# Causal masks of the scores moved from the end of stage one into its loop on GpSimd, in an attention and feed-forward kernel

## Chip, cores and metric

One Trainium2 chip, one core, one launch. The metric is the device time of the launch in microseconds (us); three runs of the kernel before gave 493.30, 492.79 and 493.47, median 493.3.

## What is computed

16 sequences of 256 rows and 256 columns, four heads of 64. The layer is an mLSTM-like cross attention without softmax, and then a quantized feed-forward part. Cut to what matters:

```python
qh = heads(_layernorm(x)); kh = vh = heads(ctx)
log_fg_mat = where(lower_triangle, cs - cs.T, -inf)      # cs: cumulated log forget gates
log_D = log_fg_mat + ig.T
D = exp(log_D - max(log_D, -1))
C = (qh @ kh.T) / sqrt(64) * D
normalizer = maximum(abs(sum(C, -1)), exp(-max_log_D))
h = C / (normalizer + 1e-6) @ vh
x = x + norm_per_head(h) * outnorm_scale
x = x + ffn(_layernorm(x))                               # 16-bit activations, 4-bit weights
```

The mask is the lower triangle of `where`: a key may count only for queries at or behind it. The kernel sets the scores above the diagonal to 0 by GpSimd's `affine_select`, before they are multiplied with the decays.

## The kernel before, in words

The work is written engine by engine, each engine with its own program in order, tied together by semaphores. There are five stages; the change and the prediction touch the first two and the seam to the third.

**Stage one, a loop over 16 batches.** VectorE's step b has the BN statistics of batch b (`stats`, L1089, and `stats_join`, L1097), then the normalisation of batch b - 1 (`norm_q`, L1106, two instructions of 128x256). GpSimd's `rstd1` stands between them: it adds the epsilon (L517) and takes the power of -1/2 (L520), so its result has one step of time. From batch 4 on each step also dequantizes one twelfth of the feed-forward weights: block maximum L1133 first, then the statistics, the block scale L1128, its reciprocal L1139, the rounding L1141, after that `norm_q`, and L1144 last. TensorE transposes the normalised batch (L869) and computes its scores (L908), ScalarE evacuates the queries (L633) and the scores (L653, two key halves per batch, each raising `scores_evac`) from PSUM to SBUF. So the scores of a batch reach SBUF some steps after its statistics.

**Masks.** When its loop is over, GpSimd waits for the two small constants and masks all 16 batches, two instructions per batch (L529): of each score half the four 128x128 blocks on the diagonal, 512 columns. Each raises `masked`.

**The seam.** Meanwhile VectorE computes the gate logarithms (L1188 to L1209, with ScalarE's exponential and logarithm and TensorE's cumulated sums), and splits the nine parts of the scaled weights into two 16-bit halves: TensorE transposes a part (L922), ScalarE scales it (L672, two buffers), VectorE casts it (L1181) and subtracts (L1183). These are `split_weights(0)` to `(8)`: 0 to 2 write `wg_area`, 3 to 5 `wu_parts`, 6 to 8 `wd_parts`. Split 0 stands ahead of the logarithm's rest (L1197), split 1 behind the running maximum (L1204), the others after L1209. SP stores the running maximum (L430) and loads it back spread over partitions (L437).

**Stage three, again a loop over batches.** ScalarE's exponentials of the decays (L705, L713) stand behind the last L672 in its program; VectorE multiplies them with the scores (`products`, L1253, which waits for `masked`), TensorE forms the weighted sums (L973, L976). GpSimd first writes the ones of `v_aug` (L534) and copies means (L543, which needs the gates' floor and the loaded values).

Then come the projections, the gate chain, the products and the down projection; the change has no instruction there.

`over_batches` writes four steps out and runs the others as a loop with a register; `lagging(part, lag, ...)` runs a part for the batch `lag` steps behind.

Of the kernel before, what the change touches and what calls it, by code (L numbers as in the profile page):

```python
# [30 lines left out]
BATCH = 16  # L31
# [7 lines left out]
UNROLL = 4  # L39
# [15 lines left out]
STRIPS = 3 * FF * HID // (P * HID)  # L55
W_PARTS = BATCH - UNROLL
W_LAG = UNROLL
W_PART = STRIPS * HID // W_PARTS
QMAX16 = 2.0 ** 15 - 1.0
QMAX4 = 7.0  # L60
# [7 lines left out]
def bass_xattn_ffn(nc, x, ctx_nat, ctx_t, gate_w, gate_b, norm_scale, w_gate, w_up, w_down, out):  # L68
# [5 lines left out]
    with es:  # L74
# [3 lines left out]
        def sem(name):  # L78
            return es.enter_context(nc.semaphore(name))
# [7 lines left out]
        def at(off, n):  # L87
            return arena[:, off:off + n]
# [52 lines left out]
        gate_w_mat = at(A_TMP + 4096, 2 * KT * GPAD).rearrange("p (k g) -> p k g", g=GPAD)  # L141
        w_int = at(A_TMP + 5376, W_PART // 2).bitcast(I16)
        block_max = at(A_TMP + 5568, STRIPS * HID // BLOCK)
        block_s, block_inv = [at(A_TMP + 5712 + i * W_PART // BLOCK, W_PART // BLOCK) for i in range(2)]
        w_tmp = [at(A_TMP + 6144 + i * 512, 512) for i in range(2)]
# [43 lines left out]
        consts_loaded = sem("consts_loaded")  # L189
# [133 lines left out]
        def apart(eng, count):  # L323

            if not isinstance(count, int):
                eng.sem_inc(passed, 1)

        def over_batches(eng, steps, tail=0, groups=1):


            for b in range(groups * UNROLL):
                steps(b, b % UNROLL)
            with eng.Fori(groups, BATCH // UNROLL) as it:
                for u in range(UNROLL):
                    steps(it * UNROLL + u, u)
            for b in range(BATCH, BATCH + tail):
                steps(b, b % UNROLL)

        def lagging(part, lag, b, u):
            n = b - lag  # L340
            if isinstance(b, int) and not 0 <= n < BATCH:
                return
            part(n, (u - lag) % UNROLL)
# [21 lines left out]
        def scores_of(n, off, size):  # L365
            o = n * SCORES + off
            return at(o, size) if isinstance(n, int) else at_dyn(o, size)
# [130 lines left out]
        def _(pool):  # L498
# [14 lines left out]
            def rstd1(n, v):  # L513
                s = v % 2
                pool.wait_ge(stats_done, n + 1)
                apart(pool, n + 1)
                pool.tensor_scalar(rstd[:, s, :, :], mean_var[:, s, :, 1:2], LN_EPS, None, ALU.add).then_inc(rstd_eps, 1)  # L517
                pool.wait_ge(rstd_eps, n + 1)
                apart(pool, n + 1)
                pool.tensor_tensor(rstd[:, s, :, 0], rstd[:, s, :, 0], minus_half[:, 0:HALVES], ALU.pow).then_inc(rstd_ready, 1)  # L520

            over_batches(pool, lambda b, u: lagging(rstd1, 0, b, u))
            pool.wait_ge(consts_loaded, 32)

            for n in range(BATCH):
                for half in range(HALVES):
                    block = scores_of(n, half * NH * SEQ, NH * (SEQ, P)[half]).rearrange("p (q s) -> p q s", q=NH)[:, :, 0:P]
                    pool.wait_ge(scores_evac, n * 2 + (half + 1))
                    pool.affine_select(out=block, in_=block, compare_op=ALU.is_ge, fill=0.0, base=0,  # L529
                                       pattern=[[0, NH], [1, P]], channel_multiplier=-1).then_inc(masked, 1)  # L530
            pool.wait_ge(gates_evac, GROUPS)
            pool.wait_ge(scores_ready, 2 * BATCH)
            for i in range(2):
# [529 lines left out]
        def _(dve):  # L1063
# [46 lines left out]
            def step1(b, u):  # L1110
                lagging(stats, 0, b, u)
                lagging(stats_join, 0, b, u)
                lagging(norm_q, 1, b, u)


            def part_of(t, off, size):
                return at_dyn(off + t * size, size)

            def blocks(t):
                return t.rearrange("p (b k) -> p b k", k=BLOCK)  # L1120

            def of_blocks(t):
                return t.unsqueeze(2).broadcast_to([P, W_PART // BLOCK, BLOCK])

            def block_scales(t):
                bm = part_of(t, A_TMP + 5568, W_PART // BLOCK)
                dve.wait_ge(w_step, t * 3 + 1)
                dve.tensor_scalar(block_s, bm, 1.0 / QMAX4, TINY, ALU.mult, ALU.max).then_inc(w_step, 1)  # L1128

            def step_with_weights(b, u):  # L1130
                t = b - W_LAG
                w = part_of(t, A_W, W_PART)
                dve.tensor_reduce(part_of(t, A_TMP + 5568, W_PART // BLOCK), blocks(w), AX.X, ALU.max,  # L1133
                                  apply_absolute_value=True).then_inc(w_step, 1)
                lagging(stats, 0, b, u)
                block_scales(t)
                lagging(stats_join, 0, b, u)
                dve.wait_ge(w_step, t * 3 + 2)
                dve.reciprocal(block_inv, block_s).then_inc(w_step, 1)  # L1139
                dve.wait_ge(w_step, t * 3 + 3)  # L1140
                dve.tensor_tensor(blocks(w_int), blocks(w), of_blocks(block_inv), ALU.mult).then_inc(w_rounded, 1)  # L1141
                lagging(norm_q, 1, b, u)
                dve.wait_ge(w_rounded, t + 1)
                dve.tensor_tensor(blocks(w), blocks(w_int), of_blocks(block_s), ALU.mult).then_inc(w_dq, 1)  # L1144

            for b in range(W_LAG):
                step1(b, b % UNROLL)
                if b == 1:
                    gate_weights()
            dve.wait_ge(w_loaded[0], 16)  # L1150
            for b in range(W_LAG, 2 * UNROLL):
                step_with_weights(b, b % UNROLL)
# [452 lines left out]
```

## Time and profile before

| | |
|---|---|
| median of 3 runs | 493.3 us (492.79 to 493.47) |
| profiled execution | 492.73 us, its span 491.0 us |
| busy, share of the span | TensorE 359.2 us (73%), VectorE 382.2 (78%), ScalarE 304.0 (62%), GpSimd 225.7 (46%) |
| stage one | from the start to about 52 us |
| masks L529 | x32, 22.6 us busy, 51.2 to 73.8 us |
| gate logarithms and weight splits | 59.4 to 78.0 us |
| first product of stage three L1253 | 78.28 us |

The shares are means over stages with different limits: in the first 52 us VectorE is nearly always busy, in the seam engines wait for one another, and later stages have limits of their own. So what the change does is read from these two stages and not from the shares. Times of rows are in microseconds from the start of the span. In the rows DVE is VectorE, ACT ScalarE, PE TensorE, POOL GpSimd and SPq the DMA queue of SP.

### The profile page before, as it was taken

To read this page: it belongs to the slowest core of one execution; us is meant where nothing else is said; L and a number is where in the kernel's file an instruction comes from. 1 tells how busy PE (TensorE), PEld (TensorE's weight loads), DVE (VectorE), ACT (ScalarE), POOL (GpSimd) and SP (SyncE) were. 2 spreads that over 40 slices of the span, in tenths; PEclk is the share of its full clock that TensorE was granted. 3 is DMA by queue.
4 is the path that set the end of the run, shared out by engine and by line. 5 is a ranking of instruction groups with operands and counts; after the bars stand their busy time and mean duration, and the time that the engine had idled before them with its cause. 6 is when DMAs were issued, how large, how long until landed. Compare 5 with 4: busy or idle time off the path is not lost.

```text
span 491.0 us, 7246 instructions
## 1 busy us (share of the span) xinstructions
PE 359.2 (73%) x2108; PEld 250.5 (51%) x2108; DVE 382.2 (78%) x698; ACT 304.0 (62%) x445; POOL 225.7 (46%) x193
## 2 busy tenths in 40 slices
PE   2987966989889896269999999999200000699997
PEld 1765645978788785124444443333000000488886
DVE  5999587799999998836665479999988888666651
ACT  2776636656766764435455399999849995624220
POOL 4433990687787786300000057777748775000000
PEclk9999965555555555579999999999755555599999
DMA  8860072354345421100000014330604200224332
GB/s 323 341 228 1 3 177 85 116 141 155 112 119 172 129 84 44 43 0 0 0 0 0 1 80 177 128 129 1 252 4 156 100 1 3 82 97 163 125 131 85
DMA packets 27654, 48.98 MB, mean 100 GB/s; under 512 B 17968, under 2 KB 19696, under 8 KB 26096
## 3 DMA queue, kind: packets, MB, share of 16 engines
q1 hardware_dynamic: 27632, 48.73, 28.6%
q8 instruction: 9, 0.15, 0.1%
q14 instruction: 13, 0.11, 0.1%
HBM read 33.98 MB, written 14.75 MB: 99 GB/s over the span
## 4 chain that ended last, share of the span: by engine, by line
PE 32%; DVE 32%; ACT 15%; issue 11%; POOL 5%; DMA 1%; DVEq 1%; SPq 0%; ACTq 0%; POOLq 0%
PE psum L1009 15%; PE psum L1042 13%; POOL head_gain L556 5%; ACT arena L797 5%; DVE arena L1253 4%; ACT arena L823 4%; DVE umax L1407 4%; DVE gsmax L1432 3%; DVE sumsq L1258 2%; DVE wg_area L1437 2%; DVE xmax L1305 2%; DVE floor_n L1238 2%; ACT arena L802 2%; PE psum L908 1%; ACT wg_area L809 1%
## 5 line engine op out<-in xcount | busy, mean ns | idle before, releaser
L601 POOL TENSOR_TENSOR arena<-arena,wg_area 128x1024 int32 x24 | 56.8, 2367 | 99.9 <-DVE wg_area L1437 99.9
L973 PE MATMUL psum<-arena 128*128 128x66 f32 x256 | 71.6, 427 | 7.8 <-DVE arena L1253 4.4
L973 PEld LDWEIGHTS psum<-arena 128*128 128x128 f32 x256 | 62.6, 328 | 15.1 <-DVE arena L1253 9.1
L1042 PE MATMUL psum<-wd_parts,arena 128*128 128x256 f16 x576 | 65.9, 279 | 4.4 <-DVE arena L1550 4.4
L1009 PE MATMUL psum<-arena,wu_parts 128*128 (+1 forms) x288 | 65.9, 380 | 4.3 <-ACT arena L794 3.5
L1009 PE MATMUL psum<-arena,wg_area 128*128 (+1 forms) x288 | 63.7, 385 | 3.3 <-DVE arena L1392 3.3
L1042 PEld LDWEIGHTS psum<-wd_parts,arena 128*128 128x128 f16 x576 | 57.6, 100 | 12.7 <-issue 4.7
L860 PE MATMUL psum<-ident,red 128*128 128x128 f32 x6 | 2.5, 410 | 70.6 <-DVE red L1370 54.0
L1400 DVE TENSOR_REDUCE gmax<-arena (+1 forms) x24 | 29.3, 1220 | 27.0 <-ACT arena L781 27.0
L1009 PEld LDWEIGHTS psum<-arena,wu_parts 128*128 128x128 f16 x288 | 27.0, 98 | 42.6 <-ACT arena L794 9.2
L1009 PEld LDWEIGHTS psum<-arena,wg_area 128*128 128x128 f16 x288 | 28.4, 99 | 38.4 <-issue 5.5
L781 ACT ACTIVATE arena<-psum 128x1024 f32 (+1 forms) x24 | 24.6, 1024 | 32.7 <-PE psum L1009 32.7
L848 ACT ACTIVATE arena<-arena,sc 128x1536 int16<-128x1536 int32 x15 | 22.9, 1568 | 33.9 <-DVE arena L1550 28.0
L614 POOL TENSOR_TENSOR arena<-arena 128x1024 int32<-128x1024 int32 (+1 forms) x15 | 35.6, 2389 | 15.5 <-ACT arena L797 9.5
L735 ACT ACTIVATE arena<-arena,shift,rstd 128x256 f32<-128x256 f32 (+1 forms) x32 | 17.5, 592 | 39.5 <-DVE shift L1299 39.5
L556 POOL TENSOR_TENSOR head_gain<-head_var,minus_half 128x8 f32<-128x8 f32 x16 | 27.1, 1694 | 29.8 <-DVE head_var L1264 29.8
L976 PE MATMUL psum<-arena 128*128 128x66 f32 x128 | 40.6, 421 | 0.0
L1253 DVE SCALAR_TENSOR_TENSOR arena<-arena 128x1024 f32<-128x1024 f32 (+1 forms) x32 | 38.9, 1221 | 1.8 <-ACT arena L705 1.8
L1559 DVE SCALAR_TENSOR_TENSOR arena<-psum,sc,arena 128x256 f32<-128x256 f32 x32 | 15.3, 482 | 29.3 <-PE psum L1042 28.6
L860 PEld LDWEIGHTS psum<-ident,red 128*128 128x128 f32 x6 | 1.0, 166 | 72.6 <-issue 58.3
L976 PEld LDWEIGHTS psum<-arena 128*128 128x128 f32 x128 | 35.0, 333 | 0.0
L797 ACT ACTIVATE arena<-arena,sc 128x1024 int32<-128x1024 f32 (+1 forms) x24 | 27.0, 1133 | 8.4 <-DVE sc L1467 8.4
(146 smaller groups left out, 796.4 us busy)
## 6 DMA issues: line engine op xcount, KB each, us to landing
arena<-running_max SPq DMA_DIRECT2D x16, 512.0 KB, 3.9
up_spill<-arena SPq DMA_DIRECT2D x4, 1536.0 KB, 5.1
arena<-up_spill SPq DMA_DIRECT2D x4, 1536.0 KB, 6.5
arena<-x SPq DMA_DIRECT2D x8, 512.0 KB, 6.3
arena<-ctx_t SPq DMA_DIRECT2D x4, 1024.0 KB, 7.2
arena<-ctx_nat SPq DMA_DIRECT2D x16, 256.0 KB, 4.9
x_spill<-arena SPq DMA_DIRECT2D x8, 512.0 KB, 2.7
arena<-x_spill SPq DMA_DIRECT2D x8, 512.0 KB, 4.2
```

The source lines that it names most:

```text
L556: pool.tensor_tensor(head_gain[:, s, :], head_var[:, s, :], minus_half[:, :], ALU.pow).then_inc(gain_ready, 1)
L601: pool.tensor_tensor(int_pair(c, j), int_pair(c, j), sigq[j], ALU.mult).then_inc(gs_ready, 1)
L614: pool.tensor_tensor(int_pair(up_slot, j), int_pair(gate_slot, j), int_pair(up_slot, j), ALU.mult).then_inc(o_rest, 1)
L781: act.activation(slot_pair(slot, j), bank_pair[j], ACT.Copy).then_inc(evac_sem, 1)
L797: act.activation(int_pair(slot, j), slot_pair(slot, j), ACT.Copy, scale=col(INV_U)).then_inc(uq_ready, 1)
L848: act.activation(o_int[j], at(O_SLOTS[k] * SLOT + j * SLOT // 2, SLOT // 2).bitcast(I32), ACT.Copy, scale=col(INV_O)).then_inc(oi_ready, 1)
L973: last = pe.matmul(o, decay[s][:, place(h) * SEQ + half * P:place(h) * SEQ + (half + 1) * P], v_aug[v // PAIR][:, v % PAIR, 0, h, :], star ...
L976: last = pe.matmul(o, decay[s][:, NH * SEQ + place(h) * P:NH * SEQ + (place(h) + 1) * P], v_aug[v // PAIR][:, v % PAIR, 1, h, :], start=Fa ...
L1009: last = pe.matmul(bank[ft][:, :], parts[:, wp, k, ft * P:(ft + 1) * P], chunk_xq(c, xp, k), start=(n == 0 and k == 0), stop=(n == 2 and k ...
L1042: last = pe.matmul(bank[t][:, 0:HID], o_parts[v][:, o:o + P], wd_parts[:, wp, k, :], start=(q == 0 and k == 0), stop=(q == 2 and k == FT - 1))
L1253: dve.scalar_tensor_tensor(part, part, 1.0, scores_of(n, off, size), ALU.min, ALU.mult).then_inc(c_ready, 1)
L1400: dve.tensor_reduce(dst, slot_pair(slot_of(c), j), AX.X, ALU.max, apply_absolute_value=True).then_inc(done, 1)
```

## The change

`rstd1` keeps its two instructions. The loop on GpSimd is written out for all 16 batches, and from batch 3 on the masks of the batch three before follow each rstd; the masks of batches 13 to 15 come after the loop, and the wait for the constants after them.

```diff
+MASK_LAG = 3
...
-            over_batches(pool, lambda b, u: lagging(rstd1, 0, b, u))
-            pool.wait_ge(consts_loaded, 32)
-
-            for n in range(BATCH):
+            def mask(n):
                 for half in range(HALVES):
                     block = scores_of(n, half * NH * SEQ, NH * (SEQ, P)[half]).rearrange("p (q s) -> p q s", q=NH)[:, :, 0:P]
                     pool.wait_ge(scores_evac, n * 2 + (half + 1))
                     pool.affine_select(out=block, in_=block, compare_op=ALU.is_ge, fill=0.0, base=0,
                                        pattern=[[0, NH], [1, P]], channel_multiplier=-1).then_inc(masked, 1)
+
+            for b in range(BATCH):
+                rstd1(b, b % UNROLL)
+                if b >= MASK_LAG:
+                    mask(b - MASK_LAG)
+            for n in range(BATCH - MASK_LAG, BATCH):
+                mask(n)
+            pool.wait_ge(consts_loaded, 32)
             pool.wait_ge(gates_evac, GROUPS)
```

GpSimd's program around the rstd of batches 3 and 4, before:

```order
L517 TENSOR_SCALAR rstd<-mean_var 128x2 [waits stats_done]
L520 TENSOR_TENSOR rstd<-rstd,minus_half 128x2 [waits rstd_eps]
L333 UNCONDITIONAL_BRANCH
L333 ISA
L517 TENSOR_SCALAR rstd<-mean_var 128x2 [waits stats_done]
L520 TENSOR_TENSOR rstd<-rstd,minus_half 128x2 [waits rstd_eps]
L515 REGISTER_ALU
```

and in the changed kernel, where all lines behind the new constant and the moved block have other numbers (L518 and L521 are L517 and L520 of before, L527 is L529):

```order
L518 TENSOR_SCALAR rstd<-mean_var 128x2 [waits stats_done]
L521 TENSOR_TENSOR rstd<-rstd,minus_half 128x2 [waits rstd_eps]
L527 AFFINE_SELECT arena<-arena 128x4x128 [waits scores_evac]
L527 AFFINE_SELECT arena<-arena 128x512 [waits scores_evac]
L518 TENSOR_SCALAR rstd<-mean_var 128x2 [waits stats_done]
L521 TENSOR_TENSOR rstd<-rstd,minus_half 128x2 [waits rstd_eps]
```

Between the rstd of one batch and that of the next there are now two masks, each with its own wait for ScalarE's evacuation of the scores of three batches before; the loop's branch and register instructions are gone.

The end of GpSimd's part in stage one, in the changed kernel, with the rstd of batch 15 ahead and the ones of `v_aug` (L534 before, L540 now) behind:

```order
L518 TENSOR_SCALAR rstd<-mean_var 128x2 [waits stats_done]
L521 TENSOR_TENSOR rstd<-rstd,minus_half 128x2 [waits rstd_eps]
L527 AFFINE_SELECT arena<-arena 128x4x128 [waits scores_evac]
L527 AFFINE_SELECT arena<-arena 128x512 [waits scores_evac]
L527 AFFINE_SELECT arena<-arena 128x4x128 [waits scores_evac]
L527 AFFINE_SELECT arena<-arena 128x512 [waits scores_evac]
L527 AFFINE_SELECT arena<-arena 128x4x128 [waits scores_evac]
L527 AFFINE_SELECT arena<-arena 128x512 [waits scores_evac]
L527 AFFINE_SELECT arena<-arena 128x4x128 [waits scores_evac]
L527 AFFINE_SELECT arena<-arena 128x512 [waits scores_evac]
L540 MEMSET arena 128x16 [waits scores_ready,gates_evac,consts_loaded]
```

Eight masks (batches 12 to 15) stand there where all 32 stood, and the wait for the constants has moved from the first mask to the memset. The programs of the other engines are the same.

## Rows read from the trace of the kernel before

**Rows 1.** Windows of 10 us: busy time (instructions) by engine, granted clock, DMA share, GB/s.

```profile
40.00:50.00 10.00, 7.93 (x90) 5.92 (x92) 9.66 (x34) 6.08 (x11) 3.87 (x7) 1.00 0.01 2
```

**Rows 2.** Timeline of VectorE: start us, us, engine, line, op, tiles, count.

```profile
47.91 0.54 DVE L1133 TENSOR_REDUCE arena<-arena  x1
...
49.03 0.15 DVE L1128 TENSOR_SCALAR arena<-arena 128x12 f32 x1
...
49.67 0.56 DVE L1141 TENSOR_TENSOR arena<-arena 128x384 int16<-128x384 f32 x1
50.15 0.73 DVE L1106 TENSOR_SCALAR arena<-arena,mean_var,rstd 128x256 f32 x2
50.79 0.55 DVE L1144 TENSOR_TENSOR arena<-arena 128x384 int16 x1
51.26 1.37 DVE L1106 TENSOR_SCALAR arena<-arena,mean_var,rstd 128x256 f32<-128x256 f32 x2
52.55 0.29 DVE L1162 TENSOR_REDUCE red<-arena 128x1 f32<-128x144 f32 x1
```

**Rows 3.** Timeline of GpSimd at the end of stage one, in brackets its idle time.

```profile
49.72 0.59 POOL L517 TENSOR_SCALAR rstd<-mean_var 128x2 f32<-128x2 f32 x1 [1.86 <-DVE mean_var L1097]
50.49 0.71 POOL L520 TENSOR_TENSOR rstd<-rstd,minus_half 128x2 f32<-128x2 f32 x1 [0.18 <-POOL rstd L517]
51.17 22.63 POOL L529 TENSOR_SCALAR_AFFINE_SELECT arena<-arena 128x512 f32<-128x512 f32 x32
```

**Rows 4.** Instructions of L1181 and L1183: count, ns min/median/max, first and last start.

```profile
L1181 DVE CAST wg_area<-arena x3: 395/655/850, 60.9 to 68.0; 128x512 f16<-128x512 f32 x3
L1181 DVE CAST wu_parts<-arena x3: 851/852/853, 69.6 to 73.2; 128x512 f16<-128x512 f32 x3
L1181 DVE CAST wd_parts<-arena x3: 417/419/420, 74.7 to 76.8; 128x512 f16<-128x512 f32 x3
...
L1183 DVE TENSOR_TENSOR wg_area<-arena,wg_area x3: 998/1002/1006, 61.8 to 68.7; 128x512 f16<-128x512 f32 x3
L1183 DVE TENSOR_TENSOR wu_parts<-arena,wu_parts x3: 693/998/1001, 70.5 to 74.1; 128x512 f16<-128x512 f32 x3
L1183 DVE TENSOR_TENSOR wd_parts<-arena,wd_parts x3: 693/693/693, 75.2 to 77.3; 128x512 f16<-128x512 f32 x3
```

**Rows 5.** Timeline of ScalarE and of TensorE in the seam.

```profile
71.58 0.69 ACT L672 ACTIVATE arena<-psum,sc 128x512 f32<-128x512 f32 x1 [1.12 <-DVE wu_parts L1183]
...
76.55 1.69 ACT L705 ACTIVATE arena<-arena,a_nat 128x256 f32<-128x256 f32 x4
...
74.14 1.11 PE L922 MATMUL psum<-ident,arena 128*128 128x128 f32 x4 [0.70 <-ACT arena L672]
```

**Rows 6.** Timeline of VectorE at the gate logarithms.

```profile
59.77 0.61 DVE L1190 SCALAR_TENSOR_TENSOR arena<-arena 128x128 f32<-128x128 f32 x1
60.30 0.72 DVE L1191 TENSOR_TENSOR arena<-gates,gate_bias 128x128 f32<-128x128 f32 x1
...
62.75 0.71 DVE L1197 SCALAR_TENSOR_TENSOR arena<-arena 128x128 f32<-128x128 f32 x1
...
67.80 0.27 DVE L1209 TENSOR_TENSOR arena<-arena,psum 128x128 f32<-128x128 f32 x1
```

**Rows 7.** Timeline of SP's DMA queue.

```profile
68.57 20.66 SPq L437 DMA_DIRECT2D arena<-running_max  x5
```

**Rows 8.** Instructions of L437: time from issue to landing.

```profile
DMA to landing us min/median/max: 3.3/3.9/5.1
```

**Rows 9.** Instructions of L529, the masks.

```profile
L529 POOL TENSOR_SCALAR_AFFINE_SELECT arena<-arena x32: 632/681/1083, 51.2 to 72.7; 128x512 f32<-128x512 f32 x32
```

**Rows 10.** Timeline of GpSimd (batch 4) and ScalarE (scores of batches 1 and 11).

```profile
14.07 0.71 POOL L520 TENSOR_TENSOR rstd<-rstd,minus_half 128x2 f32<-128x2 f32 x1 [0.18 <-POOL rstd L517]
...
15.97 1.51 ACT L653 ACTIVATE arena<-psum 128x1024 f32<-128x1024 f32 x2 [0.48 <-PE psum L908]
...
46.00 1.51 ACT L653 ACTIVATE arena<-psum 128x1024 f32<-128x1024 f32 x2 [0.48 <-PE psum L908]
```

## Prediction

> **What bounds the kernel now.** I read the table of windows first, then the timelines of VectorE, GpSimd and ScalarE from 8 to 90 us, then the instructions of single lines, and last the landing of the DMAs. Stage one (to about 52 us) is VectorE's: it is busy 9.66 of 10 us, GpSimd 3.87 [rows 1]. One VectorE step per batch: a block maximum L1133 at 47.91, the BN statistics, the small L1128 at 49.03, then without a gap L1141, the two L1106 and L1144, which ends at 51.34 (50.79 + 0.55) [rows 2]. GpSimd answers each step with two small instructions that end at 51.20 (50.49 + 0.71); then it masks, 32 instructions from 51.17 for 22.63 us [rows 3], so to 73.80.
>
> In those 22 us VectorE has the gate logarithms (L1188 to L1209) and nine weight splits (a cast L1181 and a subtraction L1183 each), and what the reader is to see is that the same instruction takes longer while GpSimd masks. The casts of the up weights took 0.851 to 0.853, those of the down weights, after the masks, 0.417 to 0.420; the subtractions 1.00 against 0.693 [rows 4]. VectorE is what the others wait for there: ScalarE's scaling of a weight part at 71.58 had stood idle 1.12 us for VectorE's subtraction, and the first exponentials of the next stage come behind the last of these, at 76.55 [rows 5].
>
> **The gain: the masks leave the stretch from 59 to 74 us.** In that stretch the excess of VectorE over the same shape without masks [rows 4, 6]:
> - L1190, L1191 and L1197 (0.61, 0.72, 0.71, all 128x128) against 0.27 of L1209, of as many elements: 0.34 + 0.45 + 0.44 = 1.23 us.
> - Split 0: 0.850 - 0.419 and 1.002 - 0.693: 0.43 + 0.31 = 0.74 us.
> - Splits 1 to 5: casts of 0.395, 0.655 and 0.851 to 0.853 (three): 0 + 0.24 + 3 x 0.43 = 1.53 us; subtractions, four of about 1.00 and one of 0.693: 4 x 0.31 = 1.24 us.
>
> Together 4.74 us, nearly all on the path. I take 4.5: a few tenths are waits that are filled by others (L1197 also waits for ScalarE's logarithm). What is late next is TensorE's transposes of the weights, 1.11 us for each split [rows 5], against 0.42 + 0.69 = 1.11 of VectorE; if hand-overs make that pace 1.3, eight splits lose 8 x 0.19 = 1.5 us, and the gain is 3.0. At best it is 5.0. The load of the running maxima, issued from 68.57 and landing after 3.9 us, at most 5.1 [rows 7, 8], that is at 72.5 to 73.7, covers itself today against 76.55. Its store waits for the scan behind L1197, which comes some 2.0 us earlier (1.23 + 0.74), so it lands at 70.5 to 71.7; the exponentials would come at 76.55 - 4.5 = 72.05. It fits, by little. The masks of the last three batches still come after stage one, each as its scores are evacuated. Those of 13 and 14 fall where VectorE mostly waits; those of 15 can hold it once or twice, at up to 0.43: 0 to 0.8 us, which the low end of 3.0 holds. The moved wait on the constants costs nothing: they are loaded at the start, and the memset behind it waits for the last scores anyway.
>
> **The price: twelve VectorE steps of stage one now run beside a pair of masks.** Steps 4 to 15 are new; the pair behind the last rstd runs beside the last L1106 pair now too. The nearest row for what a collision costs is just that one: the two L1106 at 50.15 took 0.73, the two at 51.26, with masks, 1.37 [rows 2]; 0.64 us a step. A maximum shows no such thing: L1162 (144 columns) took 0.29 at 52.55 beside the masks, and L1133 (384 columns) 0.54 without [rows 2], which leaves no room for a hold of 0.32. No row has BN statistics beside a mask; between nothing and 0.32 each I take nothing, since like the maximum they read one operand.
>
> So it matters where in the step the pair lands. From batch 7 on it starts at 51.17 when L1144 has 0.17 us to go, and then come the maximum and the statistics, 1.12 us (47.91 to 49.03) that pay nothing. A pair takes 2 x 0.63 to 0.68 = 1.26 to 1.36 us (the shortest and the median mask) [rows 9]: from 51.17 to 52.5, while the next L1128 is due at 51.26 + 1.12 = 52.38. About 0.1 us of each of nine steps: 0.9 us. The scores are there in time: the evacuation that starts at 46.00 ends at 47.51, and the rstd of that step at 51.20 - 3.35 = 47.85 (the last step lasts from 47.91 to 51.26) [rows 2, 10].
>
> Steps 4 to 6 are out of this phase. The rstd of batch 4 ends at 14.78 (14.07 + 0.71), but the scores of batch 1 are evacuated only at 15.97 + 1.51 = 17.48 [rows 10], so GpSimd stands in its queue at a mask, and behind it the rstd of batch 5. The result is needed one step later, so this delay is taken up, but the pair meets L1106 and L1144. Three steps at up to 0.64 are 1.9; I take 1.0, since a late VectorE brings the next pair back towards the cover. The sum of the price: 0.9 + 1.0 = 1.9 us; at least 0.3, at most 12 x 0.64 = 7.7.
>
> One rule bears on this. The Trainium skill, in "SBUF — State Buffer", section "Who interferes with whom", says that a VectorE instruction with at most one SBUF input, outside the two-port modes, doesn't contend with GpSimd. By it the maximum and the statistics cost nothing, as taken; L1162's row agrees for the maximum, and without the rule the statistics' upper bound would add 12 x 2 x 0.32 = 7.7 us.
>
> **The sum.** -4.5 + 1.9 = -2.6 us. The profiled execution took 492.73 us (span 491.0), so 490.1; it lies 0.57 under the median of 493.3, and from that the forecast is 490.7 us. Other instructions keep their number and kind. Later stages move forward as a whole.
>
> **Rivals.**
> 1. The gain is eaten up. Each step loses about 0.35 us rather than 0.1 (the pair slips half out of the cover): 12 x 0.35 = 4.2, and 493.3 - 4.5 + 4.2 = 493.0. For it: the cover is only 0.1 us too short, and a pair that is a little later meets L1128 and then L1141. Against: GpSimd's start hangs on the statistics of the same step, so its phase follows VectorE's.
> 2. Slower: the pair lands in the block from L1141 to L1144 in every step. Price 0.64 x 12 = 7.7 us, time 493.3 - 4.5 + 7.7 = 496.5. It decides itself at the rstd's end: it is now 0.14 us before the end of L1144; if it came 0.4 us earlier, before L1144 starts, or if scores came over 1.2 us after it, the masks would take the port ahead of that block. For it: steps 4 to 6 start so, and L1106 at 51.26 shows the price. Against: GpSimd's L517 takes 0.59 us, ending after L1141 (49.72 + 0.59 = 50.31 against 49.67 + 0.56) in the row of the same step [rows 2, 3], so the rstd is held back by that very block. The Trainium skill's rule for this, in "SBUF — State Buffer", section "SBUF: two separate sides", is an exclusive lock: who starts first holds the shared pair for the whole instruction. The trace agrees: 0.32 us more for each L1106.
> 3. All is hidden: price 0.3, gain 5.0, 488.6 us.
> 4. The path from 59 to 78 us wasn't VectorE's (the running maxima or TensorE set the exponentials): gain 1.5, price 1.9, 493.7. Against: the 1.12 us for which ScalarE waits for VectorE at 71.58 [rows 5].
>
> **How the numbers follow.** About 0.2% (1 us) is what a measurement of this kernel can tell from no change. Forecast (from -1 to -4.2 us) 0.57; all hidden 0.09; eaten up 0.14; path elsewhere 0.06; slower 0.14. Faster 0.66, same 0.20, slower 0.14. The range leaves out the larger part of the slower case and the best of the hidden one: 488.4 to 494.3. The forecast's own range, by its unknowns (gain 3.0 to 5.0, price 0.3 to 2.5), is 488.6 to 492.6.
>
> **What would show it.** In the changed profile: the casts of the splits at 0.42 and the subtractions at 0.69 from the first on, and the first exponentials 4.5 us closer to the end of stage one; VectorE's steps from batch 7 at 3.35 to 3.5 us; L1106 at 0.73 for two but in steps 4 to 6; the last rstd near 53 us rather than 51.2. I am wrong if the step reads 3.7 or more, if the masks lie over L1141 to L1144, or if the first exponentials wait for a DMA.

## The result, and the profile after

The changed kernel took 488.68 us (median of 4 runs, 487.78 to 489.39), against 493.05 for the kernel before (4 runs). The ratio is 0.9918, with a 95% interval of 0.9896 to 0.9939: 4.4 us less. A second measurement, in a later set of runs, gave 489.43 (5 runs), ratio 0.9933 (0.9920 to 0.9947). The forecast was 490.7, 2.6 us less than the 493.3 that it started from.

The seam first. VectorE's timeline of the changed kernel, the gate logarithms (L1196, L1197 and L1203 are L1190, L1191 and L1197 of before):

```profile
60.87 0.29 DVE L1196 SCALAR_TENSOR_TENSOR arena<-arena 128x128 f32<-128x128 f32 x1
61.08 0.28 DVE L1197 TENSOR_TENSOR arena<-gates,gate_bias 128x128 f32<-128x128 f32 x1
...
62.34 0.28 DVE L1203 SCALAR_TENSOR_TENSOR arena<-arena 128x128 f32<-128x128 f32 x1
```

They took 0.61, 0.72 and 0.71 before [rows 6]. The casts (L1187) and subtractions (L1189) of the splits in the changed kernel, with count and minimum, median and maximum in ns:

```profile
L1187 DVE CAST wg_area<-arena x3: 393/417/419, 61.3 to 66.6; 128x512 f16<-128x512 f32 x3
L1187 DVE CAST wu_parts<-arena x3: 420/420/420, 67.6 to 69.7; 128x512 f16<-128x512 f32 x3
...
L1189 DVE TENSOR_TENSOR wg_area<-arena,wg_area x3: 691/693/693, 61.7 to 67.0; 128x512 f16<-128x512 f32 x3
L1189 DVE TENSOR_TENSOR wu_parts<-arena,wu_parts x3: 692/692/693, 68.1 to 70.2; 128x512 f16<-128x512 f32 x3
```

All are as short as the down weights' were before, when the masks were over [rows 4]. ScalarE at the end of the seam, its last scaling of a weight part before:

```profile
75.96 0.69 ACT L672 ACTIVATE arena<-psum,sc 128x512 f32<-128x512 f32 x1 [0.38 <-DVE wd_parts L1183]
```

and in the changed kernel (L678 is L672 of before, L711 is L705):

```profile
72.05 0.69 ACT L678 ACTIVATE arena<-psum,sc 128x512 f32<-128x512 f32 x1 [0.38 <-DVE wd_parts L1189]
73.01 1.70 ACT L711 ACTIVATE arena<-arena,a_nat 128x256 f32<-128x256 f32 x4 [0.27 <-DMA arena<-running_max]
```

The first exponentials start at 73.01 instead of 76.55 [rows 5], 3.54 us earlier, and now they wait 0.27 us for the running maximum. Counted from the last L1144 of stage one (50.79 before, 51.96 in the changed kernel, shown below), they come after 21.05 us instead of 25.76: 4.71 less.

Stage one. VectorE in the changed kernel; L1147, L1112, L1150, L1139 and L1134 are L1141, L1106, L1144, L1133 and L1128 of before:

```profile
20.20 1.35 DVE L1112 TENSOR_SCALAR arena<-arena,mean_var,rstd 128x256 f32<-128x256 f32 x2
...
26.97 1.02 DVE L1147 TENSOR_TENSOR arena<-arena 128x384 int16<-128x384 f32 x1
...
48.61 0.55 DVE L1150 TENSOR_TENSOR arena<-arena 128x384 int16 x1
49.08 0.54 DVE L1139 TENSOR_REDUCE arena<-arena  x1
...
50.20 0.15 DVE L1134 TENSOR_SCALAR arena<-arena 128x12 f32 x1
...
51.96 0.55 DVE L1150 TENSOR_TENSOR arena<-arena 128x384 int16 x1
```

and GpSimd beside it (L518 and L521 the rstd, L527 the masks):

```profile
20.13 1.27 POOL L527 TENSOR_SCALAR_AFFINE_SELECT arena<-arena 128x512 f32<-128x512 f32 x2
...
26.34 1.24 POOL L527 TENSOR_SCALAR_AFFINE_SELECT arena<-arena 128x512 f32<-128x512 f32 x2 [1.26 <-ACT arena L659]
...
47.43 0.22 POOL L518 TENSOR_SCALAR rstd<-mean_var 128x2 f32<-128x2 f32 x1 [0.53 <-DVE mean_var L1103]
47.73 1.00 POOL L521 TENSOR_TENSOR rstd<-rstd,minus_half 128x2 f32<-128x2 f32 x1
48.59 1.66 POOL L527 TENSOR_SCALAR_AFFINE_SELECT arena<-arena 128x512 f32<-128x512 f32 x2
```

The last L1144 starts at 51.96 instead of 50.79 [rows 2]: 1.17 us of price. From batch 9 on the steps are as long as before, 3.35 (48.61 to 51.96). Nearly all of the price was paid in two steps, where GpSimd's masks lay over L1112 (1.35 for two instead of 0.73) and over L1147 (1.02 instead of 0.56): from one L1144 to the next, step 6 took 0.71 us more than before and step 8 took 0.46 more. Steps 5 and 7 lost another 0.16, which is made up for by a loop that began 0.15 us earlier in this execution.

So up to stage three: -4.71 in the seam, +1.17 in stage one, together the -3.54 that the exponentials show. It lasts through stage three: the first matmul of the gate projection comes at 209.42 instead of 212.95. The rest comes from TensorE's clock where the two long matmul stages begin. Windows from the first matmul of the gate projection, and of the down projection, to where the granted clock rises (columns as in [rows 1]; the clock is the number behind POOL, 0.50 is 1.2 GHz and 1.00 is 2.4 GHz), before:

```profile
212.95:215.73 2.78, 2.78 (x7) 0.99 (x8) 1.12 (x2) 1.15 (x1) 0.00 (x0) 0.50 0.00 0
215.73:220.00 4.27, 4.27 (x21) 1.94 (x20) 1.22 (x1) 1.18 (x2) 0.00 (x0) 1.00 0.00 0
421.51:427.36 5.85, 5.85 (x28) 4.06 (x29) 4.23 (x6) 5.70 (x4) 0.00 (x0) 0.50 0.00 0
```

and in the changed kernel:

```profile
209.42:213.86 4.44, 4.44 (x11) 1.58 (x12) 1.12 (x2) 1.15 (x1) 0.00 (x0) 0.50 0.00 0
213.86:218.00 4.14, 4.14 (x20) 1.86 (x19) 1.22 (x1) 1.89 (x2) 0.00 (x0) 1.00 0.00 0
418.75:422.07 3.32, 3.32 (x16) 2.32 (x17) 3.07 (x5) 3.17 (x3) 0.00 (x0) 0.50 0.00 0
```

TensorE is busy all through these windows, at 1.2 GHz with half as many matmuls per microsecond (11 in 4.44 us, then 20 in 4.14). The gate projection ran 4.44 us at 1.2 GHz instead of 2.78 before its clock rose to 2.4, which at half the rate costs (4.44 - 2.78) / 2 = 0.83 us; the down projection 3.32 instead of 5.85, which gives 1.27 back. Together -0.44: -3.54 - 0.44 = -3.98, and the spans differ by 491.0 - 487.0 = 4.0 us.

This -0.44 belongs to these two executions and not to the change. The profile of the second measurement of the changed kernel shows it:

```profile
209.46:215.45 5.99, 5.99 (x15) 2.15 (x16) 1.12 (x2) 1.66 (x2) 0.00 (x0) 0.50 0.00 0
419.54:423.66 4.12, 4.12 (x20) 2.86 (x21) 3.83 (x6) 3.97 (x3) 0.00 (x0) 0.50 0.00 0
```

The gate projection starts within 0.04 us of where it did in the first (209.42), yet stays at 1.2 GHz for 5.99 us instead of 4.44, and the down projection for 4.12 instead of 3.32. That costs 0.78 + 0.40 = 1.18 us, and the two spans of the same kernel differ by 488.2 - 487.0 = 1.2. So the 3.54 us at the exponentials are what the change is worth in the trace, and what the whole launch shows beyond that varies by about 1 us.

### The profile page after: what moved, and what is told of

The parts are those of the page before. It is cut to its first block, busy times and chain, and to the rows that moved or that the text cites. A ratio compares the mean times of both kernels' runs of the same rounds, so it can differ in the third digit from the quotient of the medians.

```text
span 487.0 us, 7202 instructions
## 1 busy us (share of the span) xinstructions
PE 356.6 (73%) x2108; PEld 248.5 (51%) x2108; DVE 378.4 (78%) x698; ACT 304.2 (62%) x445; POOL 223.6 (46%) x193
## 4 chain that ended last, share of the span: by engine, by line
PE 31%; DVE 28%; ACT 15%; issue 11%; DMA 6%; POOL 5%; SPq 2%; DVEq 1%; ACTq 0%; POOLq 0%
PE psum L1015 15%; PE psum L1048 13%; POOL head_gain L562 5%; ACT arena L803 5%; DMA arena<-x 4%; DVE arena L1259 4%; ACT arena L829 4%; DVE umax L1413 4%; DVE gsmax L1438 3%; DVE sumsq L1264 2%; DVE wg_area L1443 2%; DVE xmax L1311 2%; DVE floor_n L1244 2%; ACT arena L808 2%; ACT wg_area L815 1%
## 5 line engine op out<-in xcount | busy, mean ns | idle before, releaser
L1048 PE MATMUL psum<-wd_parts,arena 128*128 128x256 f16 x576 | 64.6, 276 | 4.4 <-DVE arena L1556 4.4
```

Source lines behind the costliest of these rows:

```text
L1048: last = pe.matmul(bank[t][:, 0:HID], o_parts[v][:, o:o + P], wd_parts[:, wp, k, :], start=(q == 0 and k == 0), stop=(q == 2 and k == FT - 1))
```

## The experiments

Each was timed beside the kernel before on the same chip; the edits are against the changed kernel where nothing else is said. Three things were asked: where the 1.17 us of stage one were paid, whether it is GpSimd beside VectorE that costs at all, and what of it is held.

**Four batches behind.**

```diff
-MASK_LAG = 3
+MASK_LAG = 4
```

> The masks run four batches behind their rstd instead of three. Theory (shared port): the 1.17 us by which the last L1144 of stage one came later in the changed kernel (51.96 against 50.79) were paid in steps 6 and 8 alone, where the masks waited for scores and then met L1106 and L1141. Four batches behind, the scores are always there, so every pair lies beside the maximum and the statistics: last L1144 at 50.8 to 51.0, every step at 3.2 to 3.35 us, the seam as in the changed kernel, time 487.5 us (486.5 to 488.5; the stage edges may move it by up to 1 us either way). Rival (a fixed price for masks in the loop, wherever they lie): last L1144 stays at 51.9 or later, 488.7.

Measured: 487.89 us (6 runs), ratio 0.9904 (0.9888 to 0.9919). VectorE's last L1144 (here L1150), and the first exponentials:

```profile
50.83 0.55 DVE L1150 TENSOR_TENSOR arena<-arena 128x384 int16 x1
```

```profile
72.22 1.71 ACT L711 ACTIVATE arena<-arena,a_nat 128x256 f32<-128x256 f32 x4 [0.60 <-DMA arena<-running_max]
```

Stage one ends as before (50.83 against 50.79) with eleven pairs of masks ahead of that instruction and a twelfth beside it: they cost nothing. The rival of a fixed price fell. The seam, though, isn't quite as short as in the changed kernel: of the 1.13 us won, 0.79 arrive at the exponentials, since ScalarE now waits 0.60 us for the running maximum. In time, the ratio of 0.9904 lies below both of the changed kernel (0.9918 and 0.9933), but beyond the interval only of the second, so the gain over lag 3 rests on the traces.

**No masks.** The masks are left out, and `products` waits for `scores_evac` instead of `masked`.

```diff
-                dve.wait_ge(masked, 2 * n + (half + 1))
+                dve.wait_ge(scores_evac, 2 * n + (half + 1))
```

> Leaves the masks out: GpSimd runs the rstd alone in stage one, the products wait for the evacuation of the scores instead; the scores above the diagonal stay in. Theory: as the steady steps pay nothing for their masks, stage one ends where it did before (last L1144 at 50.8), the seam takes what it takes in the changed kernel (21.0 us from the last L1144 to the first exponential, against 25.8 before), and the time is that of the run with lag 4 within 0.7 us: 487.5. Rival (masks beside maximum and statistics still cost something): steps shorter than 3.34 us, and more than 1 us under lag 4.

Measured: 487.60 us (5 runs), ratio 0.9899 (0.9885 to 0.9913). VectorE's last L1144 (here L1139), ScalarE's first exponentials (here L700), and the BN statistics L1089 of one step without masks and with lag 4 (a pair of masks runs there from 47.45 to 49.10):

```profile
50.89 0.55 DVE L1139 TENSOR_TENSOR arena<-arena 128x384 int16 x1
```

```profile
72.23 1.70 ACT L700 ACTIVATE arena<-arena,a_nat 128x256 f32<-128x256 f32 x4 [0.56 <-DMA arena<-running_max]
```

```profile
48.46 0.74 DVE L1084 BATCH_NORM_STATS2 bn_raw<-arena 128x6 f32 x2
48.41 0.74 DVE L1095 BATCH_NORM_STATS2 bn_raw<-arena 128x6 f32 x2
```

The two kernels can't be told apart, in stage one, in the seam or in time: with lag 4 the masks are free. The pair also answers another question, since TensorE's clock in the seam differed. Windows of 66 to 72 us, with lag 4:

```profile
66.00:72.00 6.00, 4.17 (x16) 2.86 (x16) 5.83 (x12) 3.87 (x6) 1.30 (x3) 0.50 0.66 178
```

and without masks:

```profile
66.00:72.00 6.00, 2.63 (x16) 1.68 (x16) 5.83 (x12) 3.92 (x6) 1.06 (x3) 1.00 0.63 166
```

At 0.50 and at 1.00 VectorE is busy the same 5.83 us, and ScalarE's last scaling of a weight part starts at 70.92 and 70.98. So the transposes of the weights, which the prediction had as what is late next, don't set the seam at either clock.

**The pair in the block.** Lag 4, with the masks ahead of the rstd.

```diff
+                if b >= MASK_LAG:
+                    pool.wait_ge(stats_done, b + 1)
+                    mask(b - MASK_LAG)
                 rstd1(b, b % UNROLL)
-                if b >= MASK_LAG:
-                    mask(b - MASK_LAG)
```

> Lag 4, and the pair of masks is moved ahead of the rstd of its step, behind the wait for the statistics: it then lies beside L1141, L1106, L1106 and L1144. Theory: those four are held, each step from 4 to 15 costs 0.6 to 0.9 us more (3.95 to 4.25), stage one ends 7 to 10 us later, the seam is as in the changed kernel; 495.5 us (493 to 498), so more than before although the masks are out of the seam. Rival (what counts is only that the masks leave the seam): 487 to 489.

Measured: 495.51 us (4 runs), ratio 1.0061 (1.0045 to 1.0078): slower than before. VectorE (L1148 is L1141 of before, L1113 is L1106, L1151 is L1144):

```profile
48.70 0.97 DVE L1148 TENSOR_TENSOR arena<-arena 128x384 int16<-128x384 f32 x1
49.59 1.04 DVE L1113 TENSOR_SCALAR arena<-arena,mean_var,rstd 128x256 f32 x2
50.55 0.55 DVE L1151 TENSOR_TENSOR arena<-arena 128x384 int16 x1
```

and GpSimd:

```profile
48.62 1.54 POOL L527 TENSOR_SCALAR_AFFINE_SELECT arena<-arena 128x512 f32<-128x512 f32 x2 [1.49 <-DVE mean_var L1104]
```

L1141 takes 0.41 us more and the two L1106 0.31 more, 0.72 a step, from the same 32 masks and the same order of everything else on VectorE; stage one ended 7.9 us later. So it matters where in the step they lie, and rival 2 of the prediction was a real case: this is its place and about its price (0.64 was taken).

**Two batches behind.**

```diff
-MASK_LAG = 3
+MASK_LAG = 2
```

> Masks two batches behind. The scores of batch b - 2 are evacuated about 3.5 us after the rstd of batch b, so GpSimd stands at a mask in every step and the rstd of the next batch comes behind it. Theory: the pair starts near L1144 instead of at its end, price 0.3 us a step (0 to 0.64), the late rstd just meets its norm_q or holds it by some tenths: stage one 2 to 8 us longer than before, 492 us (489 to 496). Rival (the order alone decides, three or two is the same): 488.7.

Measured, one run: 496.79 us. The direction was right, the size too small: the last L1144 came 9.4 us later than before, not 2 to 8. In one place the late rstd did more than hold `norm_q` by tenths. GpSimd, then VectorE:

```profile
14.47 1.23 POOL L527 TENSOR_SCALAR_AFFINE_SELECT arena<-arena 128x512 f32<-128x512 f32 x2 [3.75 <-ACT arena L659]
15.67 0.22 POOL L518 TENSOR_SCALAR rstd<-mean_var 128x2 f32<-128x2 f32 x1
```

```profile
16.72 1.52 DVE L1112 TENSOR_SCALAR arena<-arena,mean_var,rstd 128x256 f32<-128x256 f32 x2 [2.89 <-POOL rstd L521]
```

GpSimd stood 3.75 us at the first mask with the rstd of batch 3 behind it, and VectorE stood 2.89 us for that rstd. The other eleven steps paid half a microsecond each on average, from nothing to 1.06.

**Memsets for masks.** The kernel before; each mask becomes two memsets that read nothing.

```diff
-                    pool.affine_select(out=block, in_=block, compare_op=ALU.is_ge, fill=0.0, base=0,
-                                       pattern=[[0, NH], [1, P]], channel_multiplier=-1).then_inc(masked, 1)
+                    pool.memset(block[:, 0:2, :], 0.0)
+                    pool.memset(block[:, 2:4, :], 0.0).then_inc(masked, 1)
```

> The kernel before with its masks at their old place, but each mask is replaced by two memsets of two heads each: GpSimd writes the same 512 columns and reads nothing (the scores on the diagonal blocks are zeroed, so the masking is left out). This asks which port is held. If it is the reading of a second operand, the subtractions L1183 and the logarithm's L1190, L1191, L1197 (two SBUF operands) beside GpSimd's memsets take 0.69 and 0.28 us, as without masks, and only casts L1181 (one operand, but twice the width a tick, 0.42 for 512 columns) may still be held (0.5 to 0.85). If any GpSimd instruction holds VectorE, all of them stay long (0.6 to 0.7 and 1.0). The Trainium skill, in SBUF — State Buffer, section Who interferes with whom, says the first. Time: 488 to 492 us by the first, 491 to 493 by the second.

Measured, one run: 502.43 us, outside both expected ranges. VectorE at the end of stage one:

```profile
51.38 14.64 DVE L1106 TENSOR_SCALAR arena<-arena,mean_var,rstd 128x256 f32<-128x256 f32 x2
```

The first of two L1106 was held for 14.3 us, until the memsets paused. The logarithms came later and met no memsets, so the question stayed open. The next run puts `pool.wait_ge(q_ready, BATCH)` ahead of the memsets.

> The last memset run (masking left out, the 512 columns of each mask zeroed by two memsets that read nothing) held VectorE's L1106, which has one operand, for the whole row of memsets, so the gate logarithms came after them and nothing was learnt of instructions with two operands. Here GpSimd waits for the last normalised batch first, so the memsets run without a gap from about 52.7 to 65.7 us and meet L1188, L1190, L1191 (two SBUF operands, 128x128, due from 59.4). Theory (what a two-operand instruction and a mask share is the reading): those three take 0.27 to 0.30 us beside the memsets, and the cast L1181 behind them is held until the memsets end, 4 to 5 us. Rival (any GpSimd instruction holds any of these): L1188 itself is held to the end of the memsets near 65.7. Time by the theory 492 to 496 us.

Measured, one run: 487.12 us. This too misses the expected 492 to 496. VectorE (every line one higher than before), then GpSimd:

```profile
59.48 0.29 DVE L1189 TENSOR_TENSOR arena<-gates,gate_bias 128x128 f32<-128x128 f32 x1 [2.52 <-ACT gates L644]
59.81 0.29 DVE L1191 SCALAR_TENSOR_TENSOR arena<-arena 128x128 f32<-128x128 f32 x1
60.02 0.28 DVE L1192 TENSOR_TENSOR arena<-gates,gate_bias 128x128 f32<-128x128 f32 x1
60.22 0.42 DVE L1182 CAST wg_area<-arena 128x512 f16<-128x512 f32 x1
60.68 0.69 DVE L1184 TENSOR_TENSOR wg_area<-arena,wg_area 128x512 f16<-128x512 f32 x1
```

```profile
60.31 0.58 POOL L530 MEMSET arena<- 128x256 f32 x1
```

Instructions with two operands run at their own length beside GpSimd instructions that only write. So what a two-operand instruction and a mask share is the reading. The Trainium skill, in "SBUF — State Buffer", section "Who interferes with whom", says just that, and the trace agrees: 0.29, 0.28 and 0.69 beside memsets, 0.61, 0.72 and 1.00 beside masks [rows 4, 6]. The memsets are also half as long as a mask, a difference that wasn't tested by itself. The half of the expectation on the cast was wrong, and the time with it: the cast took 0.42, and it was a memset that waited (0.58 instead of 0.31). It went on like this to the end of the seam: GpSimd wrote memsets from 52.2 to 70.7 us, all nine casts took 0.42 to 0.46, and the exponentials came at 71.92, 21.02 us behind the last L1144. A GpSimd that is busy beside the seam isn't what made it long; its masks were.

**The changed kernel again, and a shorter seam.** The first was expected as follows.

> The changed kernel again, beside the next one on the same chip. Both theories: ratio to before 0.990 to 0.993, last L1144 near 52.0.

It gave the 489.43 us told above; its stage one ended 0.96 us late. The other has lag 4 and issues the second pair of value loads behind the first two loads of the running maxima:

```diff
-            for p in range(2):
-                load_v(p, p)
+            load_v(0, 0)
...
             for u in range(UNROLL):
                 load_max(u, u)
+                if u == 1:
+                    load_v(1, 1)
```

> Lag 4, and the loads of the second pair of values are issued behind the loads of the first two running maxima instead of ahead of the maxima's store. With lag 4 ScalarE waited 0.60 us for the running maximum, whose store took 3.5 us to land beside the values' loads (2.0 before). Theory (the queue of DMAs is now the end of the seam): the store lands in 2.0 to 2.5 us, ScalarE waits 0 to 0.2 us, the first exponential comes 71.6 to 71.8, 0.4 to 0.6 us earlier than with lag 4; time 487.3 us. Rival (the seam's end is still VectorE's splits, or the values come too late and hold the weighted sums): 487.9 or more.

Measured: 487.64 us (4 runs), ratio 0.9898 (0.9883 to 0.9914), below the changed kernel's interval of the same set. ScalarE, then SP's DMA queue:

```profile
71.38 1.69 ACT L712 ACTIVATE arena<-arena,a_nat 128x256 f32<-128x256 f32 x4
```

```profile
64.17 0.55 SPq L430 DMA_DIRECT2D running_max<-run_max  x1
66.20 0.84 SPq L437 DMA_DIRECT2D arena<-running_max  x2
```

The store landed after 2.0 us instead of 3.5, the wait is gone, and the exponentials come at 71.38, 0.84 us before lag 4's, more than forecast; 0.13 of this is an earlier end of stage one. In time the two can't be told apart (0.9904 and 0.9898, each within 0.0016): the clock's edges move a launch by as much.

## Why the prediction was right, point by point

**The gain.** Taken at 4.5, measured 4.71: right in the mechanism, and so close partly by luck, since two omissions nearly cancel. The excess counted in the rows (4.74) left out two instructions of the same stretch, L1188 and L1202, each of which took 0.29 in the changed kernel:

```profile
59.38 0.36 DVE L1188 TENSOR_TENSOR arena<-gates,gate_bias 128x128 f32<-128x128 f32 x1 [2.52 <-ACT gates L643]
64.76 0.51 DVE L1202 TENSOR_TENSOR a_nat<-arena 128x128 f32<-128x128 f32 x1
```

With their 0.07 and 0.22 the excess is 5.03. From L1188 (59.38 before, 60.54 in the changed kernel) to ScalarE's last scaling (75.96 and 72.05) the seam became 5.07 us shorter: all of it came off the path, and no tenths were filled by other waits. Then 0.37 were lost again, as the exponentials start 0.96 us behind that scaling instead of 0.59, at the running maximum. The run with the shorter seam, where that wait is gone, has 20.68 us from the last L1144 to the exponentials, 5.08 less than before. The masks of batch 15 at the end held nothing. The rival in which the path wasn't VectorE's fell: its shorter instructions moved the exponentials nearly one for one.

**The price of the steady steps.** This is the term that was mis-sized: 0.9 us was taken for nine steps at 0.1, and the seven of them in phase, 9 to 15, paid 0. The reckoning let the pair end 0.1 us too late for L1128. In the changed kernel a pair takes 1.66, longer than reckoned, since L1144 holds its first mask (1.07, the second 0.63), and ends at 50.25 beside an L1128 that starts at 50.20; VectorE pays nothing. That BN statistics pay nothing beside a mask, which no row of before showed, is shown by the run without masks: 0.74 for two either way, and steps from 9 on that agree within 0.02 us. The reason given for it, one operand, isn't enough by itself: L1106 and the casts read one tensor too, and masks made them longer (1.37 instead of 0.73, 0.85 instead of 0.42).

**The price of the late masks.** Taken at 1.0, for steps 4 to 6. Measured 0.80 there, nearly all in step 6, and 0.53 more in steps 7 and 8, which had been counted as steady. The mechanism was right: GpSimd behind its late masks is out of phase until the scores lead again. Which steps pay isn't fixed: in the second measurement it was step 5, and the last L1144 came 0.96 us late.

```profile
17.11 1.36 DVE L1112 TENSOR_SCALAR arena<-arena,mean_var,rstd 128x256 f32<-128x256 f32 x2
```

**The running maximum.** "It fits, by little" was wrong by 0.27 us, and exponentials that wait for a DMA had been named as a sign of being wrong; this one did occur, and cost 0.37. The store was taken to move forward unchanged; it came while the loads of the values still ran and landed after 3.5 us instead of 2.0. While it was under way the DMA engines were 0.67 busy on average, 0.16 before. With lag 4 this wait is 0.60.

**Rivals 1 to 3.** Rival 1 fell: the steps in phase lost nothing, where it took 0.35 from each. Rival 2 didn't occur in the changed kernel; the run with the pair in the block shows what it costs where it does: 495.5, where 496.5 was worked out. One argument against it was wrong: the rstd isn't held back by L1141 any more. L518 now takes 0.22 instead of 0.59 [rows 3] and L521 1.00 instead of 0.71, so the sum is nearly the same (1.30 to 1.31 from start to end against 1.48) and the pair still starts at L1144. The run without masks has these lengths too, so the masks aren't their cause; what it shares with the changed kernel is the loop written out. Rival 3, all hidden, gave 488.6, and the time alone (488.68) would fit it better than the forecast. The traces decide against it: the price was 1.17, not 0.3, and the gain 4.71, not 5.0. With lag 4 and the later value loads its case comes true, at 487.64: stage one ends 0.09 us earlier than before, and the gain is 5.08.

**What the sum left out.** Stages behind the seam don't only move: the clock's edges gave 0.44 us in the profiled pair, which is luck. Price and gain as forecast make -2.6; as measured they make -3.54, and -3.98 with the edges. The forecast's own range was added up wrongly at its upper end: a gain of 3.0 and a price of 2.5 make 492.8, not 492.6.

## What to carry to other kernels

Moving GpSimd work into a busy loop of VectorE can be free or cost more than it saves, depending on what it lies beside. Here a pair of masks of 1.3 us cost nothing beside a maximum and BN statistics (1.12 us), and 0.7 us a step beside the rounding and the normalisation (L1141 with two operands, L1106 with one), so look at where the phase puts it and at how long the same VectorE instruction takes there, not at how idle GpSimd is. Take the lag so that an in-order engine never stands at work whose input isn't there: in the traces one batch more took the price from 1.17 us to nothing, and one less made stage one 9.4 us longer and the one run of that kernel slower than before. When such a seam gets shorter, look at the DMA that had been covered, and what it now runs beside. And take the worth of an edit from the stage where it acts: here two executions of one kernel differ by 1.2 us in stages that the edit doesn't touch.

## What the runs showed that was not expected

- A VectorE instruction can be held through a whole row of GpSimd instructions, not only one: L1106, which has one operand, stood 14.3 us beside memsets that follow one another every 0.25 us, while in the later run a cast got through at once and a memset waited. Why the one was passed over and the other not stays open.
- A store of 64 KB landed after 3.5 us where the DMA engines were 0.67 busy on average while it was under way, after 2.0 where they were 0.16 busy.
- The gate projection spent 2.8 to 6.0 us at the lower clock when it began, the down projection 3.3 to 5.9, in three executions of these two kernels with the same matmuls there. At half the rate that makes up to 1.6 us of difference, more than some of the changes tried here are worth. Two starts of the gate projection only 0.04 us apart differed by 1.55 us there, so when the stage begins doesn't settle it.
